# The first place of projections of each attention step, ahead of the turns of the probabilities

### What does this kernel compute?

```python
# attention: query = layernorm(x), key = value = ctx
qh = (query @ Wq.T).reshape(b, q, 16, 64) * scaling
kh = (key @ Wk.T).reshape(b, k, 16, 64)
vh = (value @ Wv.T).reshape(b, k, 16, 64)
attn = softmax(einsum('bqhd,bkhd->bhqk', qh, kh))
out = einsum('bhqk,bkhd->bqhd', attn, vh).reshape(b, q, 1024) @ Wo.T + bo
x = x + tanh(g_xattn) * out
# experts: xt = layernorm(x) by tokens
topk_vals, topk_idx = top_k(xt @ router_w.T, 2)
g = sigmoid(topk_vals); g = g / (g.sum(-1) + 1e-10)
for e in range(8):
    ge = sum(where(topk_idx == e, g, 0))
    h = silu(xt @ w_gate[e]) * (xt @ w_up[e])
    y = y + ge * (h @ w_down[e])
x = x + tanh(g_ffn) * y
```

### What does the change do?

In every step, place A stands ahead of the turns on TensorE instead of behind them, and the moves of place A stand ahead of the copies of the turned probabilities in ScalarE's list. VectorE's list is as it was, and so are the order of the fills among themselves and their two banks.

```diff
@@ scalar, body
                     exp_some(0, 1)
+                    run("A")
                     for c in range(2):
                         move_turned(n, j, c, early=bd.first and j == 0)
-                    run("A")
                     exp_some(1, then)
                     run("B")
                     move_values(n, j)
```

### What did one profiled run look like?

One profiled execution on the slowest core, in us unless ns is written; L12 is line 12 of the kernel. 1 busy time (PEld: TensorE's weight loads), 2 busy tenths in 40 slices (PEclk: granted clock), 3 DMA queues, 4 the chain that ended last, 5 costly groups with the idle time before them and its releaser, 6 DMA issues.

```text
span 662.4 us, 17829 instructions
## 1 busy us (share of the span) xinstructions
PE 579.5 (87%) x5099; PEld 504.5 (76%) x5100; DVE 444.5 (67%) x1369; ACT 448.6 (68%) x1659; POOL 296.5 (45%) x565
## 2 busy tenths in 40 slices
PE   3889989889998999899899989999978998999971
PEld 3778878878787878878787878888766877778851
DVE  3687777776766677776666767776674665755556
ACT  2578877786787777787777867787863556555540
POOL 4354425353443525253442616253252755557642
PEclk9899999998999999999999989999995999999996
DMA  8130000000000000000000010000011322253486
GB/s 223 48 117 17 1 18 18 20 31 10 24 9 24 16 16 16 16 16 24 24 12 20 16 48 16 0 16 8 11 50 36 90 78 78 76 132 96 109 244 185
DMA packets 48471, 33.24 MB, mean 50 GB/s; under 512 B 5416, under 2 KB 45488, under 8 KB 48432
## 3 DMA queue, kind: packets, MB, share of 16 engines
q1 hardware_dynamic: 39152, 21.10, 12.1%
q0 software_dynamic: 4608, 9.51, 4.2%
q10 hardware_dynamic: 4672, 2.17, 1.2%
HBM read 19.03 MB, written 13.73 MB: 49 GB/s over the span
## 4 chain that ended last, share of the span: by engine, by line
PE 64%; ACT 16%; issue 7%; DVE 6%; DMA 4%; SPq 1%; POOL 1%; POOLq 0%; ACTq 0%; DVEq 0%
PE pj L922 10%; PE m L991 8%; PE sa L966 8%; ACT p_buf L730 8%; PE pj L883 7%; PE pj L885 5%; PE pj L884 4%; PE m L978 4%; PE pj L1087 3%; ACT pT_buf L740 3%; ACT qkT L717 2%; DMA xt<-sorted_rows 2%; PE m L1062 1%; PE sb L883 1%; PE sa L883 1%
## 5 line engine op out<-in xcount | busy, mean ns | idle before, releaser
L539 POOL TENSOR_SCALAR ve<-mv 128x1 f32<-128x1 f32 (+1 forms) x48 | 24.3, 506 | 197.9 <-DVE mv L1239 177.8
L680 POOL DMA_INDIRECT results<-p_buf,places x80 | 77.5, 969 | 53.3 <-DVE p_buf L1402 27.4
L730 ACT ACTIVATE p_buf<-sa,neg_maxa 128x128 f32<-128x128 f32 x256 | 94.8, 399 | 4.4 <-DVE neg_maxa L1285 4.4
L740 ACT COPY pT_buf<-m 128x512 f32<-128x512 f32 x128 | 69.4, 604 | 37.9 <-PE m L978 37.9
L730 ACT ACTIVATE p_buf<-sb,neg_maxb 128x128 f32<-128x128 f32 x256 | 94.5, 386 | 0.0
L922 PE MATMUL pj<-woT,oT 128*128 128x128 f32 x512 | 67.2, 286 | 19.1 <-ACT qkT L717 17.6
L624 POOL DMA_INDIRECT sorted_rows<-rows,slot x64 | 66.8, 1044 | 31.5 <-issue 17.8
L922 PEld LDWEIGHTS pj<-woT,oT 128*128 128x128 f32 x512 | 61.2, 196 | 21.8 <-issue 13.9
L966 PE MATMUL sa<-qkT 64*128 64x128 f32 x512 | 75.9, 290 | 0.1
L966 PE MATMUL sb<-qkT 64*128 64x128 f32 x512 | 75.9, 290 | 0.0
L744 ACT COPY oT<-m 128x512 f32<-128x512 f32 x64 | 38.9, 607 | 52.3 <-PE m L991 52.1
(11 more groups left out here) (195 smaller groups left out, 1616.8 us busy)
## 6 DMA issues: line engine op xcount, KB each, us to landing
xt<-sorted_rows SPq DMA_DIRECT2D x80, 65.0 KB, 1.8
qkT<-results SPq DMA_DIRECT2D x16, 256.0 KB, 4.7
x_in<-in_x SPq DMA_DIRECT2D x16, 128.0 KB, 2.2
c_in<-in_ctx SPq DMA_DIRECT2D x16, 128.0 KB, 2.4
out<-qkT ACTq DMA_DIRECT2D x8, 256.0 KB, 2.6
results<-p_buf,places POOLq DMA_INDIRECT x80, 2.3
sorted_rows<-pad_rows SPq DMA_DIRECT2D x2, 520.0 KB, 5.1
sorted_rows<-pad_rows SPq DMA_DIRECT2D x16, 65.0 KB
```

Source lines behind the costliest of these rows:

```text
L680: nc.gpsimd.indirect_dma_start(results, bass.IndirectOffsetOnAxis(places[:, r:r + 1], axis=0), y[:, r, :], None)\
L730: op = nc.scalar.activation(p_buf[:, c, m % PRING, i * P:(i + 1) * P], s_ps[m % 2][c][:, i * P:(i + 1) * P], ACT.Exp, bias=neg_max[c][:, m ...
L740: nc.scalar.copy(pT_buf[:, c, :], mixed(j, c)[:, :]).then_inc(probsT_ready[c], 1)
```

### What were the times without the change?

| | before |
|---|---|
| median of three runs | 667.3 us |
| profiled execution, its own time | 664.42 us |
| its span | 662.4 us |
| mean granted TensorE clock | 0.973 |
| TensorE busy (matmuls) | 579.5 us, 87% |
| VectorE busy | 444.5 us, 67% |
| ScalarE busy | 448.6 us, 68% |
| chain that ended last, TensorE's share | 64% |
| chain that ended last, ScalarE's share | 16% |

### What was expected?

TensorE's list was taken to set the pace in attention. Terms of 0.75 + 0.15 + 0.1 - 0.2 = 0.8 us a unit over some 15 units gave 12 us, less 2, so 677 us, range 668 to 684.

### What happened to the run time?

Change in run time: +3.3%.

The changed kernel takes 690.4 us (median of four runs, 686.24 to 691.86) against 667.0 us before (four runs, 666.05 to 670.99): a ratio of 1.033, 95% interval 1.028 to 1.039. It is 23.4 us slower; 10 us had been forecast.

The account below looks back on a forecast made before the run.

Parts of the forecast that it names:

- TensorE sets the pace, and fills side by side lose what the turns hid: Attention steps: TensorE's list limits; with places C and A adjacent, the 1.03 us turns no longer hide the bank moves.
- Step 1 loses 0.75 us a unit: Start of step 1: QK6 must wait until VectorE empties QK5's bank, starting at about 311.5 us; some 0.75 us lost.
- Steps 0 and 2 lose 0.25 us a unit: Starts of steps 0 and 2: fills wait for the output projection's bank, losing 0.1 us and some 0.15 us a unit.
- Step 3 gains 0.2 us: Start of step 3: QK0 waits for V3's bank, but most of the rank fill's wait goes; gain about 0.2 us.
- The first and last bodies and VectorE's slack give back 2 us: Whole kernel: 2 us taken off the 12 us loss for the first and last bodies and slack VectorE wins back.
- The other side, 658 us: Joints: VectorE catches up, moves end in time, rank fill's 13.1 us go; about 658 us; faster by over 1%: chance 0.09.

### Why was the prediction right in kind and wrong in size?

The main cause of the 23 us: projections ahead of the turns stand directly behind the last fills of the step before. All fills share two PSUM banks, so TensorE waits out the move of a bank that eight turns (1.03 us) had hidden; this makes 14.6 of the 26.6 us by which the profiled span grew. A second cause makes 6.9 us: in the last four steps, which have no projections, the turns now stand behind a fill that waits 2 to 3 us for its rows, and the clock falls behind these waits. With place A ahead of the turns on TensorE alone (of ScalarE's moves only X2T's ahead of the turned copies) the kernel takes 692.7 us; with ScalarE's new order alone 665.2 us, 1.7 us less than the 666.9 us beside it. With only the first two fills of place A in step 1, X2T and the projection QK6, swapped in the changed kernel, so that the full bank is asked for 0.7 us later, it takes 680.8 us, and 7.4 of the 9.6 us gained lie in the steps 4 to 60.

- *TensorE sets the pace, and fills side by side lose what the turns hid.* Right, by the two halves of the change run alone and by the swap.
- *Step 1 loses 0.75 us a unit, since QK6 waits for QK5's move.* Right; 0.84 us measured (5.47 to 6.31 us between scores). The forecast's own figures give 0.86 (QK6 possible at 310.64 us, its bank free at 311.5), so 0.75 was a slip to the low side. The weight loads show the wait whole: 0.64 us for QK5's move by VectorE and 0.20 us for QK4's by ScalarE.
- *Steps 0 and 2 lose 0.25 us a unit, waiting for the output projection's bank.* The right cause, and too small a term. They lose 0.31 and 0.38 us in the changed kernel, and with the change in these two steps alone the kernel took 675.7 us, 8.7 us more. The forecast took the end of the move for the start of the next fill. In step 2 the turned inputs (XT) start 0.23 us behind it. In step 0 the second projection (QK3) starts 0.06 us behind it, but its second matmul follows after 0.22 us instead of 0.11. Why XT's first matmul comes so late was not isolated; it waits for two inputs besides the bank.
- *Step 3 gains 0.2 us, as most of the rank fill's wait goes.* The wait did go, from 13.1 to 3.5 us. The step gained only 0.05 us, since X2T, the small fill that the rank fill needs, now also waits for V2's bank: the weight loads in front of it waited 8.8 us for that move, 15 times.
- *The first and last bodies and VectorE's slack give back 2 us.* This is the step that failed most. The last four steps grew by 6.9 us. X2T waited for its normalized rows before as well, but now the turns stand behind it, so turns, copy and values come one after another. With these four steps alone put back, the kernel takes 681.8 us, 8.6 us less. In the profiles these last steps take 29.7 to 30.8 us in the three kernels with the new order on TensorE there, and 22.4 to 26.0 us in the five without. The larger part of the growth is the clock. An estimate, from each TensorE row of the chain there less its length at full speed, is 7.4 us lost to it in the changed kernel and 3.0 us before. From 504 to 518 us the granted clock was 0.63 of full speed in the changed kernel, and an output projection at the lower level (1.2 GHz) took 3.75 us instead of 2.02. The first fall came right behind a wait of 2.3 us, the second during one of 3.0 us. "TensorE: Matmul & The Clock Gate" of the Trainium skill, in "What's actually happening", has the array at 1.2 GHz when idle and at 2.4 GHz when busy; the trace agrees with these two levels.
- *The other side, 658 us: VectorE catches up and the moves end in time.* It doesn't happen at the joint of step 1, which costs most. VectorE was idle 0.18 us before QK5's copy and the wait was still there: from the start of QK5's last matmul to the free bank there are 1.0 us (322.30 to 323.30), though VectorE was early. Ahead of the output projection's addition it was idle for 1.5 us or more. Only V3's copy, in step 3, could start some 0.1 us sooner.

The sum: a unit costs 1.32 us more and not 0.8; from step 4 to step 60 this is 14.6 us net, as the kernel before lost some 3 us of its own to two short falls of the clock there. Another 6.9 us lie in the last four steps and 1.5 us behind them. The remaining 3.6 us, ahead of step 4, are for the most part chance, of the execution that was profiled: 2.7 of them stand ahead of the first step's scores, where the granted clock was 0.63 instead of 0.88, and with ScalarE's new order alone, in 665.2 us, the scores start as late. With both repairs (X2T behind QK6, and the last four steps in the old order) the kernel takes 676.1 us, so 14 of the 23 us are accounted for by them; the joints of steps 0 and 2 make 8.7 us when they stand alone.

### What carries over to other kernels?

Work that runs between two groups of a shared double buffer hides the buffer's turnaround; before moving it, write down for each pair of neighbours which bank the second takes, who empties it and how long the whole handover takes, from the last matmul into the bank to the first one of the next fill, and don't count on the emptying engine being early. Read such waits from the starts of the matmuls, before and after: rows of idle time can leave out a part of them. If the groups must touch, put the item whose bank was freed long ago first. Price the unusual steps (the last ones, without filler work) on their own: an item that waits for a slow chain should stand behind what is ready, not ahead of it.

### What was not expected of the hardware?

- Idle time in the rows of matmuls can be far less than the wait. QK6 stood 0.64 us by the weight loads and 0.45 us by the matmuls, and XT lost 0.33 us where its row shows 0.17. The opposite trap stands in the weight loads: 0.17 us "issue" ahead of the first scores is listed in nearly every step after the change and in 14 before, but from matmul to matmul this way takes 0.21 us in both kernels.
- "TensorE: Matmul & The Clock Gate" of the Trainium skill, in "Architectural detail: the array is 16× 32×32, not 1× 128×128", says that TensorE can pull weight loads ahead of matmuls in flight. The trace agrees where projections are followed by the turns (weights at 324.06 us, matmul at 324.15, the last projection matmul at 324.04). It shows no such lead behind a wait (QK6: both at 323.36) and none for the first scores behind the turns (both at 325.12).
- Waits of 2 to 3 us at the end of attention came with a granted clock of half speed for the work behind them: eight turns took 1.75 to 1.95 us instead of 1.03. Within the steady steps even the rank fill's waits of 1.0 to 1.3 us had such a fall behind them, two in the kernel before and two with the change in steps 0 and 2 alone, out of 13 waits each. In the six kernels where this wait was down to 0.3 us or less, the clock did not fall in the steady steps.
- ScalarE's order by itself moved two waits of 13 us against each other (the rank fill's went, the values' came) and the time by 0.3% only.
